# Ones matmuls placed behind values matmuls, and the second norm's rows behind the exponentials, in a conditioned transformer layer

### What is the reference?

```python
# x (16, 512, 512), t_emb (16, 512), 16 heads of 32, FFN width 2048, float32 throughout
def _L0_cond_ref(x, t_emb, ...):
    xn = _layernorm(x, ln1_w, ln1_b)
    shift_a, scale_a = jnp.split(t_emb @ wt_attn + bt_attn, 2, axis=-1)
    xn = _modulate(xn, shift_a, scale_a)
    q, k, v = (xn @ w + b for each)          # split into heads
    scores = jnp.einsum('bhqd,bhkd->bhqk', q, k) / math.sqrt(hd)
    attn = jax.nn.softmax(scores, axis=-1)
    out = jnp.einsum('bhqk,bhkd->bhqd', attn, v)
    x = x + (out @ wo + bo)
    xn = _layernorm(x, ln2_w, ln2_b)
    shift_f, scale_f = jnp.split(t_emb @ wt_ffn + bt_ffn, 2, axis=-1)
    xn = _modulate(xn, shift_f, scale_f)
    h = jax.nn.gelu(xn @ w1 + b1, approximate=False)
    return x + (h @ w2 + b2)
```

### Which lines change?

The ones matmuls move from two even slots without values matmuls (16g + 16 and 16g + 24) to the slots before them (16g + 14 and 16g + 22), where `add_keys` is called right behind `attend`. The last group's first half, which ran behind the passes, is kept there by the condition. The reciprocals start at slot 16g + 24 instead of 16g + 25. On ScalarE the modulation of the second norm's turned rows goes behind the exponentials of its slot. On the DMA queue the load of half of `wt_ffn` is issued at slot 57 instead of 59 of the first pass, which puts it ahead of the stack loads of slot 58.

```diff
-        SUMS_AT = {16 * g + 16 + 8 * part: (g, part) for g in range(2 * NG) for part in range(2)}
+        SUMS_AT = {16 * g + 14 + 8 * part: (g, part) for g in range(2 * NG) for part in range(2) if (g, part) != (2 * NG - 1, 0)}
         COPY_AT = {16 * (hp // 2) + (24 if hp % 2 else 16): hp for hp in range(NH)}
-        RECIP_AT = {16 * g + 25 + c: (g, c) for g in range(2 * NG) for c in range(3)}
+        RECIP_AT = {16 * g + 24 + c: (g, c) for g in range(2 * NG) for c in range(3)}
...
-        WT_LOAD_AT = {(-1, 59): 1, (0, 4): 0}
+        WT_LOAD_AT = {(-1, 57): 1, (0, 4): 0}
...
-                        for when, kind, rel, f in TURNS:
-                            if kind == "f" and when + F_LAG == tau and rel in live:
-                                if f == 0:
-                                    act.wait_ge(mod_done, 2)
-                                modulate_second(b + rel, f, f_bank(f))
                         if 0 in live and tau % 2 == 0:
...
                         for when, kind, rel, n in TURNS:
                             if kind == "x" and b >= 0 and when + 1 == tau and rel in live:
                                 modulate_rows(b + rel, n)
+                            if kind == "f" and when + F_LAG == tau and rel in live:
+                                if n == 0:
+                                    act.wait_ge(mod_done, 2)
+                                modulate_second(b + rel, n, f_bank(n))
```

### What did one profiled run look like?

One profiled execution on the slowest core, in us unless ns is written; L12 is line 12 of the kernel. 1 busy time (PEld: TensorE's weight loads), 2 busy tenths in 40 slices (PEclk: granted clock), 3 DMA queues, 4 the chain that ended last, 5 costly groups with the idle time before them and its releaser, 6 DMA issues.

```text
span 439.4 us, 7452 instructions; the slowest of 8 cores (435.4 to 439.4 us)
## 1 busy us (share of the span) xinstructions
PE 420.0 (96%) x2098; PEld 295.9 (67%) x2098; DVE 245.5 (56%) x404; ACT 190.0 (43%) x325; POOL 140.6 (32%) x121
## 2 busy tenths in 40 slices
PE   6989989999999999999989999999999999999997
PEld 6667746643464656656635468888888888888885
DVE  4468626558465656656673595445444875554423
ACT  1262336567455464443385954212154533333310
POOL 4036047635335255642744421300512111110000
PEclk9999999999999999999999999999999999999999
DMA  6967574414133351403322436212212453231002
GB/s 145 309 220 168 144 186 145 108 24 100 46 74 72 71 173 33 113 24 75 74 72 72 146 107 214 87 49 61 84 48 98 143 192 97 95 98 48 0 1 95
DMA packets 23351, 45.15 MB, mean 103 GB/s; under 512 B 3472, under 2 KB 3600, under 8 KB 23312
## 3 DMA queue, kind: packets, MB, share of 16 engines
q1 hardware_dynamic: 23312, 44.68, 35.9%
HBM read 29.92 MB, written 2.10 MB: 73 GB/s over the span
## 4 chain that ended last, share of the span: by engine, by line
PE 81%; DMA 5%; issue 3%; ACT 3%; DVE 3%; SPq 3%; POOL 1%; ACTq 0%; DVEq 0%; POOLq 0%
PE ps L537 19%; PE st_pair L657 10%; PE s_pair L657 10%; PE ps L503 7%; PE ps L467 7%; PE s_pair L578 7%; PE st_pair L564 6%; PE ps L420 5%; PE ps L477 4%; PE ps L518 3%; DMA wt_raw_attn<-wt_attn 3%; SPq L1270 2%; DMA stack<-staging_second 2%; ACT probs L818 1%; POOL y_sums L1164 1%
## 5 line engine op out<-in xcount | busy, mean ns | idle before, releaser
L1000 DVE TENSOR_REDUCE neg_max<-s_pair 128x1 f32<-128x512 f32 x120 | 77.2, 685 | 60.9 <-PE s_pair L578 60.3
L818 ACT ACTIVATE probs<-st_pair 128x512 f32<-128x512 f32 x116 | 62.9, 595 | 48.4 <-PE st_pair L564 47.8
L1164 POOL TENSOR_TENSOR x_sums<-probs 128x512 f32<-128x512 f32 x32 | 41.9, 1331 | 98.7 <-ACT probs L818 95.8
L863 ACT ACTIVATE hid_full<-ps,vec 128x512 f32<-128x512 f32 x32 | 22.0, 687 | 67.2 <-PE ps L537 62.9
L1083 DVE CAST hid<-hid_full 128x512 fp32r<-128x512 f32 x32 | 14.3, 447 | 61.8 <-PE s_pair L657 60.7
L657 PE MATMUL st_pair<-w_ring,hid 128*128 128x512 f32 x192 | 48.8, 390 | 0.0
L657 PE MATMUL s_pair<-w_ring,hid 128*128 128x512 f32 x192 | 48.7, 389 | 0.0
L537 PE MATMUL ps<-xnT,w_ring 128*128 128x512 f32 x192 | 48.4, 398 | 0.0
L537 PE MATMUL ps<-attnT,w_ring 128*128 128x512 f32 x192 | 46.1, 389 | 0.0
L1164 POOL TENSOR_TENSOR y_sums<-probs 128x512 f32<-128x512 f32 x32 | 41.7, 1321 | 10.9 <-ACT probs L818 7.9
L578 PEld LDWEIGHTS s_pair<-stack 96*128 96x128 f32 x120 | 19.6, 190 | 37.3 <-issue 35.8
(11 more groups left out here) (155 smaller groups left out, 567.6 us busy)
## 6 DMA issues: line engine op xcount, KB each, us to landing
stack<-staging SPq DMA_DIRECT2D x84, 128.0 KB, 2.3
raw_high<-w SPq DMA_DIRECT2D x32, 256.0 KB, 2.8
raw<-w SPq DMA_DIRECT2D x31, 256.0 KB, 2.7
wt_raw_attn<-wt_attn SPq DMA_DIRECT2D x4, 512.0 KB, 10.4
xz<-x_part SPq DMA_DIRECT2D x2, 1024.0 KB, 9.0
wt_raw_ffn<-wt_ffn SPq DMA_DIRECT2D x4, 512.0 KB, 7.2
stack<-staging_second SPq DMA_DIRECT2D x12, 128.0 KB, 4.6
xz<-x_part SPq DMA_DIRECT2D x2, 512.0 KB, 6.4
```

The costliest lines, as they stand in the source:

```text
L818: act.activation(probs[:, 2 * (m % PRING) + e, :], ST[e][:], ACT.Exp, scale=SCALE).then_inc(full_done, 1)
L863: act.activation(hid_full[:, i % 2, :], HB[i % 2][:], ACT.Gelu, bias=vec[:, col["b1"] + i % KF:col["b1"] + i % KF + 1]).then_inc(gelu_done, 1)
L1000: dve.tensor_reduce(neg_max[:, h // 2 % 2, h % 2, s + e:s + e + 1], s_banks(bb, (SUB * h + s) // 2)[1][:, e, :], AX.X, ALU.max, negate=Tru ...
L1164: pool.tensor_tensor(y_sums[:, e, :] if y else x_sums[:, part, e, :], probs[:, 2 * (first % PRING) + e, :], probs[:, 2 * (second % PRING) ...
```

### How fast was the old version?

| | |
|---|---|
| median of 3 runs | 443.19 us (440.26 to 443.77) |
| profiled execution | 440.92 us, span of the slowest core 439.4 us |
| TensorE matmul busy | 420.0 us (96%) |
| VectorE, ScalarE, GpSimd busy | 245.5, 190.0, 140.6 us |
| chain that ended last, by engine | PE 81%, DMA 5%, issue 3%, ACT 3%, DVE 3% |
| ones matmuls (line 518) | 79.8 to 256.6 us, 16 groups |
| one exponential (line 818), one row maximum (line 1000), mean | 595 ns, 685 ns |
| TensorE waits for the second norm's rows (line 603, on line 774) | 1.1 us, once |
| TensorE waits for `wt_ffn` (line 442) | 0.9 us, once |
| TensorE waits for copied rows (line 467, on line 796) | 1.9 us, three times |

### What was expected?

TensorE was taken to set the pace where the change acts. Groups 2.1 us, load 0.4, rows 0 and an unchanged feed-forward part sum to 2.5 us less: 443.2 - 2.5 = 440.7 us, range 437.4 to 443.8.

### Faster or slower?

Slower: a run takes 2.8% more time than it did.

The changed kernel takes 454.23 us (median of 4 runs, 453.75 to 456.72) against 441.73 us for the kernel before (median of 4 runs beside it): ratio 1.0283, 95% interval 1.0244 to 1.0322. It is slower, by about 12.5 us. The executed instructions are the same 7452.

The account below looks back on a forecast made before the run.

Parts of the forecast that it names:

- the premise of the forecast: From 79.8 to 256.6 us TensorE sets the pace: almost never idle, with few waits of over half a microsecond.
- The price of a group behind values matmuls: Directly behind values matmuls of the same 32-column shape, a ones group should not pay about 0.30 us a second time.
- The saving of 0.30 us: Per moved ones group: entering, leaving and filling, about 0.10 + 0.11 + 0.09 us, read from starts of TensorE's matmuls.
- The additions on GpSimd: Additions feeding the ones matmuls seem to be done in time; no size was given.
- The sum over the groups: Fourteen moved groups at 0.30 us make 4.2 us; roughly half counted as paying, 2.1 us less.
- two maxima, 1.37 us, against two score pairs, 0.92 us: In emptied even slots without a projection, the ones group covered this difference, so TensorE will wait instead.
- The second norm's rows: Put behind the exponentials, they move a wait from the next scores to the next turn: counted as 0.
- The earlier load: The earlier load of `wt_ffn` can return up to 0.9 us; 0.4 us was counted.
- The slow way: Joined slots delay score pairs, maxima and staged queries by 0.9 us, half not won back; with longer rows wait, 446.4 us.
- the saving of 4.2 us: 14 x 0.30 us for all moved ones groups, taken off in the slow way's sum 443.2 + 6.3 - 4.2 + 1.1.

### Why was the prediction wrong?

The forecast was 440.7 us, 2.5 us less than before; the kernel became 12.5 us slower (ratio 1.0283, interval 1.0244 to 1.0322).

**Main cause.** The ones matmuls left slots in which TensorE waits for ScalarE and VectorE, and entered slots in which TensorE's own work sets the pace. There each group costs 0.86 us, and the slots they left become little shorter, some not at all. Moved alone, the ones matmuls made the kernel 2.28% slower (1.0183 to 1.0273); with the same matmuls in both places it was 2.47% slower (1.0210 to 1.0285). Fourteen groups more or fewer in the old slots, 16.7 us of TensorE's work, thus made a difference of 0.7 us. A part of this is the clock, which fell more often with the old slots empty; on a core where it stayed up, emptying twelve of these slots returned some 2.8 of 14.3 us. So in the old slots the ones matmuls were nearly free. That TensorE was busy for 97 of 100 us there, the premise of the forecast, was right as a count, but a part of that work only filled time in which it would have waited.

**The price of a group behind values matmuls: right.** The saving of 0.30 us for entering, leaving and filling once instead of twice was measured as 1.19 - 0.86 = 0.33 us. On the core looked at, the twelve slots that took in a group grew by 0.83 to 0.97 us each, most of them by about 0.86. The additions on GpSimd that feed the ones came in time, as assumed: TensorE waited for them once, 0.6 us, before and after.

**The sum over the groups: the step that failed.** About half of the groups were to pay 0.30 us and the others nothing, because TensorE would wait there. The waits were seen; their place in the sum was wrong. A group that moves always costs 0.86 us in its new slot. If the old slot then waits for its full 1.19 us, the balance is not zero but +0.86 us. The saving of 0.33 us is there only where the old slot is bound by TensorE alone; one of the twelve old slots, ahead of an output projection, returned its full price. On a core with the clock up, the twelve slots that took in a group grew by 10.4 us, against the 2.8 us that came back from the twelve left empty.

**What the ones matmuls covered.** Between the last key matmul and the first query matmul ScalarE and VectorE stage the keys: with the ones gone, TensorE waits 0.95 us and the slot stays at 3.62 us (3.63 before). Elsewhere it waits for copied rows (1.9 us before, 3.3 after), for exponentials (0.8 and 2.4) and for maxima (0.7 and 1.5). The prediction had listed the rows, the queries and the maxima as reasons for waits, and had set two maxima, 1.37 us, against two score pairs, 0.92 us; that comparison already said that such a slot can't return what is taken out of it.

**The clock: left out of the sum.** From 100 to 200 us the granted clock was 1.00 on all eight cores before. With the ones moved alone it averaged 0.97 to 0.98 on seven of eight, and with the ones also left in the old slots it was 1.00 on all eight again. One fall, behind a wait of 1.83 us, cost 1.4 us: eight values instructions took 1.93 instead of 1.06 us in a stretch whose granted clock was 0.66, a mix of full speed, 2.4 GHz, and 1.2 GHz. The same wait on another core (1.84 us) was followed by no fall. The Trainium skill (TensorE: Matmul & The Clock Gate, Part 1: The HAM clock gate) says that the array's clock is passed or halved by how busy TensorE has lately been; the trace agrees in so far as the clock held where these waits were missing, and each fall looked at stood behind one of them. The cores tell its share: over the slots in which twelve of the fourteen groups moved, a core took 152.4 to 152.6 us before and, with the ones moved, 159.2 to 159.6 us without a fall, 160.6 to 161.3 us with one and 162.2 to 162.7 us with two. So with the clock up the move cost about 7 us there, and each fall about 1.5 us more.

**The second norm's rows: right alone, wrong in company.** The order was counted as zero, and alone it costs nothing measurable (444.13 against 444.33 us). On top of the moved ones it costs about 0.95%, the distance between ratio 1.0188 with the rows put back and 1.0283 with the whole change, each against its own runs of the kernel before. In the profiles slots 108 to 126, the end of attention, took 26.6 to 26.8 us on seven of eight cores with the whole change, and 23.2 us on five of eight with the rows put back. The ones matmuls had stood between two users of one bank; without them the second waits 1.24 us for ScalarE, and the clock falls twice behind these waits on a core that had no fall there. Each part was priced against the kernel before, not against the kernel with the other part in it.

**The load and the reciprocals.** The earlier load was to return 0.4 us. The wait of 0.9 us for it is gone from the list of waits, but in the time neither it nor the earlier reciprocals could be told from nothing (ratio 1.0188 with the moved ones and both of these, 1.0228 with the moved ones alone, intervals overlapping).

**The slow way.** Its mechanism was named, a later score pair and the staged queries behind it, at 446.4 us. It took half of the added 0.9 us a slot as won back; in the time less than a tenth of what was taken out came back (0.7 of 16.7 us between the ones in both places and the ones moved), and a fifth on a core whose clock stayed up. Its sum also takes off the saving of 4.2 us, which the price of 0.9 us for a slot that takes in a group already holds; without that it comes to 450.6 us.

### What carries over to other kernels?

Before moving work out of a slot, ask what ends that slot: if the next instruction waits for another engine's chain, the work there is free, and moving it adds its full price to the place where it goes. The test is cheap: leave the work in the old place and repeat it in the new one; what that costs more than the move alone is what emptying returned, read best on cores whose clock stayed up in both. And price each part of a change with the other parts in place, above all where two of them touch the same gap.

### What was not expected of the hardware?

The granted clock fell behind single waits of TensorE, on most cores, and not on all at the same place: with the ones moved alone the stretches of lower clock lay near 120 us on three cores, near 140 us on one and near 170 us on several, and on one core there was none before 230 us. So eight cores with the same program ended between 443.3 and 451.0 us, and the slowest of them sets the time. Such a spread is not new: in the seven executions of the kernel before on the same chip the cores lay 5 to 9 us apart. What the change moved is where the clock falls.
